# Ordering an expert stage's tiles by batch, and running each batch's last stage among the tiles, in a two-layer attention and mixture-of-experts kernel

## The chip, the cores and the metric

One core of a Trainium2 chip runs the whole program as one launch. The metric is device time in microseconds (us) of that core, the median of several executions. The engines are named as the profile names them: PE (TensorE), DVE (VectorE), ACT (ScalarE), POOL (GpSimd) and SP (SyncE, which issues most transfers). Each engine takes its instructions in the order in which they are written; a wait on a semaphore holds everything behind it on that engine.

## The reference, cut to what matters

The input holds 8 batches of 512 tokens with 128 features.

```python
x = x + layernorm(causal_attention(layernorm(x)))         # one head of 128
h = layernorm(x)
h = h + narrow_attention(rmsnorm(h)) @ w_up               # 16 heads of 4: "res" in the kernel
t = rmsnorm(h)
gate = two largest of softmax(t @ router_w), made to sum to 1
y = sum over the two chosen experts e of gate[e] * (silu(t @ w1[e]) * (t @ w3[e])) @ w2[e]
out = x + layernorm(h + y)                                # the last stage
```

There are 8 experts with 256 hidden features. 4096 tokens with two choices each make 8192 rows for the experts.

## The kernel before, in words

The first part is a software pipeline over the 8 batches (stages a, p, m and f, their order on each engine written out by hand). Its last stage, f, routes a batch: DVE finds the two experts of each token, PE counts how many earlier tokens chose the same expert (step `f_rank`, with `sel_before` holding the counts of all earlier batches), and POOL scatters each token's row to HBM with indirect DMAs (`f_send`), into `token_rows`, where each expert has a region of its own. Within a region rows lie in the order of the tokens, so by batch. Along with its 128 features a row carries its destination and its gate.

Then come the tables (L1485 to L1514). From the number of rows of each expert DVE works out, for each of 71 tiles of 128 rows, which expert it belongs to and at which row of `token_rows` it begins: all tiles of expert 0, then those of expert 1, and so on. SP meanwhile sends padding rows behind each region. PE runs matmuls on ones (`keep_warm`, L734) to bridge the time.

The expert stage is a pipeline over the 71 tiles, unrolled; `tile_steps` calls each engine's `tile_step` for step numbers n of -2 to 71. In step n the engines do, each in this order:

- SP: loads the rows of tile n+2 (L704) into one of 8 buffers. It runs some ten tiles ahead of its use.
- PE: turns the rows of tile n+2 (L974), hidden layer of n+1 (L980), turns the gated hidden layer of n (L987), output layer of n-1 (L996).
- ACT: copies the turned rows of n+2 (L1107), silu of n+1 (L1113), copies the turned hidden layer of n (L1118).
- DVE: `take_dest` of n+2 (two copies of one column, L1520 and L1521), `gated` of n+1 (L1526), `result` of n-1 (L1531, from PSUM, times the gate).
- POOL: `send_result` of n-1: waits for DVE's result of that tile, then scatters its rows with one indirect DMA to `result_rows` in HBM (L1212).

After all tiles SP waits for all scatters (L717) and loads the two result rows of every token, batch by batch, into SBUF (L721), in the place where the experts' weights were. Then the last stage runs over the batches: POOL adds the two rows (`add_pair`, L1220), DVE adds `res` (L1557) and takes mean and variance (L1246 to L1253), POOL takes the reciprocal root by a power (L1232), DVE places the shift (`place_norm`, L1550), ACT normalises in four instructions (L1132), DVE adds `x1` (`finish`, L1545), SP stores (L725).

Of the kernel before, what the change touches and what calls it, by code (L numbers as in the profile page):

```python
# [32 lines left out]
P = 128  # L33
# [226 lines left out]

KZ_WORDS = 2 * G * R * T // 2
# [66 lines left out]
def program(nc, x, wq_a, wk_a, wv_a, wo_a, g1, g2, w_down, wq_b, wk_b, wv_b, w_up, router_w,  # L328
            w1, w2, w3, cos_a, sin_a, cos_b, sin_b, ident_f, future, future_t, first_slot, region_at,
            full_tiles, tile_numbers, up_to, result_at, before, padding, out):  # L330
    with ExitStack() as ctx:
        def sb(name, shape, dt=F32):
            return ctx.enter_context(nc.sbuf_tensor(name, shape, dt))
# [4 lines left out]
        def sem(name):  # L338
            return ctx.enter_context(nc.semaphore(name))
# [90 lines left out]
        sel_before = sb("sel_before", [P, NT, NE], BF16)  # L430
# [5 lines left out]
        def carve(tensor, shapes):  # L436
            views, at = [], 0
            for shape in shapes:
# [11 lines left out]
        (x_rows, x_T, silu, hid, hid_T, y_rows, gate_col, le, le2, cmp, full_sb, up_to_sb,  # L450
         chosen, tiles_of, tiles_to, pad_f, pad_uf, numbers_sb, tile_e, tile_first, tile_row, row_uf, expert_uf) = carve(
            pT[:, :, :, :].rearrange("p a s t -> p (a s t)"),
            [[BUFS, ROW], [2, D], [2, F], [2, F], [2, F], [BUFS, D], 
             [BUFS], [TILES, NE],
             [TILES, NE], [NE, FULL], [NE, FULL], [NE, NE], *[[NE]] * 5, *[[TILES]] * 6])
        yin = kz[:, :, :, :, :].rearrange("p a g r t -> p (a g r t)").bitcast(F32)\
            .rearrange("p (b n t d) -> p b n t d", b=NB, n=TOP, t=NT)
        pad_u, row_u, expert_u = (v.bitcast(U32) for v in (pad_uf, row_uf, expert_uf))
# [34 lines left out]
        tables_done = sem("tables_done")  # L493
        pads_done = sem("pads_done")
# [148 lines left out]
        def _(sp):  # L643
# [41 lines left out]
            for dst, src in ((full_sb, full_tiles), (numbers_sb, tile_numbers), (up_to_sb, up_to)):  # L685
                sp.dma_start(dst, src).then_inc(tables_in, 16)
# [20 lines left out]
            def read_rows(first, count):  # L707
                rows.update(enumerate(read_table(sp, row_u, first, count, NE * REGION + (SPARE - 1) * P), first))
# [9 lines left out]
            for b in range(NB):  # L718
                for n in range(TOP):
                    at = n * NTOK + b * T  # L720
                    sp.dma_start(yin[:, b, n, :, :], result_rows[at:at + T, :].rearrange("(p t) d -> p t d", t=NT))\  # L721
                        .then_inc(yin_in[b], 16)
            for b in range(NB):
                sp.wait_ge(final_out, b + 1)
                sp.dma_start(out[b].rearrange("(t p) d -> p t d", p=P), x1[:, b, :, :]).then_inc(out_done, 16)  # L725
            sp.wait_ge(out_done, 16 * NB)

        @block.tensor
        def _(pe):
# [79 lines left out]
            def body(stages, a, p, m, f, ring):  # L809
                for step in steps(stages, "PE"):  # L810
# [122 lines left out]
                    elif step == "f_rank":  # L933
# [10 lines left out]
                        full(ring, step, pe.matmul(bank[:, 0:NT * NE], ones[:, :],  # L944
# [13 lines left out]
            keep_warm(BRIDGE[0])  # L958
            pe.wait_ge(weights_in, 16 * N_WEIGHTS)
            pe.wait_ge(tables_done, 1)  # L960
            for bank in range(4):
                pe.wait_ge(small_free[bank], last_count[bank])
# [3 lines left out]
            def read_experts(first, count):  # L966
                experts.update(enumerate(read_table(pe, expert_u, first, count, NE - 1), first))
# [40 lines left out]
        def _(act):  # L1008
# [110 lines left out]

            def tile_step(s):  # L1120
                for part, tile in ((rows_turned, s + 2), (silu_of, s + 1), (hidden_turned, s)):
                    if tile.exists():
                        part(tile)

            tile_steps(tile_step)

            for b in range(NB):
                par = b % 2
                rstd, shift = ((a_rstd, a_nb), (p_rstd, p_m2))[par]
                act.wait_ge(final_shift, b + 1)  # L1130
                for t in range(NT):
                    last = act.activation(yin[:, b, 1, t, :], yin[:, b, 0, t, :], ACT.Identity, bias=shift[:, t:t + 1],  # L1132
                                          scale=rstd[:, t:t + 1])
                last.then_inc(final_norm, 1)

        @block.gpsimd
        def _(pool):
# [78 lines left out]
            tile_steps(lambda s: send_result(s + -1))  # L1216
            def add_pair(b):

                pool.wait_ge(yin_in[b], 16 * TOP)
                pool.tensor_tensor(yin[:, b, 0, :, :], yin[:, b, 0, :, :],  # L1220
                                   yin[:, b, 1, :, :], ALU.add)\
                    .then_inc(pair_sum, 1)

            add_pair(0)
            for b in range(NB):
                if b + 1 < NB:
                    add_pair(b + 1)
                ve, rstd = ((a_ve, a_rstd), (p_ve, p_rstd))[b % 2]
                pool.wait_ge(final_var, b + 1)
                if b >= 2:  # L1230
                    pool.wait_ge(final_norm, b - 1)
                pool.tensor_tensor(rstd[:, :], ve[:, :], neg_half[:, :], ALU.pow).then_inc(final_pow, 1)  # L1232

        @block.vector
        def _(dve):
# [58 lines left out]
            def place_results():  # L1294

                dve.wait_ge(consts_in, 16 * N_CONSTS)
# [24 lines left out]
            def body(stages, a, p, m, f, ring):  # L1321
                for step in steps(stages, "DVE"):
# [127 lines left out]
                    elif step == "f_at":  # L1450
                        wait(dve, sent, 16 * TOP * NT * f.n)
                        if first(f):
                            place_results()
                            dve.wait_ge(rows_at, 1)
# [6 lines left out]
                    elif step == "f_rank":  # L1461
                        bank = await_job(ring, step)
                        empty(ring, step, dve.tensor_tensor(
# [9 lines left out]
                    elif step == "f_count":  # L1473
                        then(f, dve.tensor_reduce(sel_sum[:, :], sel[:, :, :].rearrange("p t e -> p e t"), AX, ALU.add))
                        then(f, dve.tensor_tensor(sel_before[:, :, :], sel_before[:, :, :],
                                                  sel_sum[:, :].unsqueeze(1).to_broadcast([P, NT, NE]), ALU.add))
# [7 lines left out]

            dve.wait_ge(totals_full, 1)  # L1485
            dve.wait_ge(tables_in, 16 * 3)
            count = 0

            def table(ins):
# [5 lines left out]
            table(dve.tensor_copy(chosen[:, :], wide[:, 0, 0:NE]))  # L1495
            table(dve.tensor_tensor(pad_f[:, :], chosen[:, :], region_sb[:, 0, :], ALU.add))
            dve.tensor_copy(pad_u[:, :], pad_f[:, :]).then_inc(pads_done, 1)
            table(dve.tensor_tensor(cmp[:, :, :], chosen[:, :].unsqueeze(2).to_broadcast([P, NE, FULL]),
                                    full_sb[:, :, :], ALU.is_gt))
            table(dve.tensor_reduce(tiles_of[:, :], cmp[:, :, :], AX, ALU.add))  # L1500
            each = tiles_of[:, :].unsqueeze(1)
            table(dve.tensor_tensor(le[:, 0:NE, :], each.to_broadcast([P, NE, NE]), up_to_sb[:, :, :], ALU.mult))
            table(dve.tensor_reduce(tiles_to[:, :], le[:, 0:NE, :], AX, ALU.add))
            table(dve.tensor_tensor(le[:, :, :], numbers_sb[:, :].unsqueeze(2).to_broadcast([P, TILES, NE]),
                                    tiles_to[:, :].unsqueeze(1).to_broadcast([P, TILES, NE]), ALU.is_ge))
            table(dve.tensor_reduce(tile_e[:, :], le[:, :, :], AX, ALU.add))
            table(dve.tensor_tensor(le2[:, :, :], le[:, :, :], each.to_broadcast([P, TILES, NE]), ALU.mult))
            table(dve.tensor_reduce(tile_first[:, :], le2[:, :, :], AX, ALU.add))
            table(dve.tensor_tensor(tile_first[:, :], numbers_sb[:, :], tile_first[:, :], ALU.subtract))
            table(dve.tensor_scalar(tile_row[:, :], tile_e[:, :], float(REGION // P), None, ALU.mult))  # L1510
            table(dve.tensor_tensor(tile_row[:, :], tile_row[:, :], tile_first[:, :], ALU.add))
            table(dve.tensor_scalar(row_u[:, :], tile_row[:, :], float(P), None, ALU.mult))

            dve.tensor_scalar(expert_u[:, :], tile_e[:, :], float(NE - 1), None, ALU.min).then_inc(tables_done, 1)  # L1514
# [19 lines left out]
            def tile_step(s):  # L1534
                for part, tile in ((take_dest, s + 2), (gated, s + 1), (result, s + -1)):
                    if tile.exists():
                        part(tile)

            tile_steps(tile_step)

            stats = ((a_st, a_mv, a_ve, a_rstd, a_nb), (p_st, p_mv, p_ve, p_rstd, p_m2))

            def finish(b):
                dve.wait_ge(final_norm, b + 1)
                dve.tensor_tensor(x1[:, b, :, :], x1[:, b, :, :], yin[:, b, 1, :, :], ALU.add).then_inc(final_out, 1)  # L1545
# [7 lines left out]
            for b in range(NB):  # L1553
                st, mv, ve, _, _ = stats[b % 2]
                dve.wait_ge(pair_sum, b + 1)
                total = yin[:, b, 0, :, :]
                dve.tensor_tensor(total, total, res[:, b, :, :], ALU.add).then_inc(y_sum, 1)  # L1557
                dve.wait_ge(y_sum, b + 1)
                norm_stats(lambda t: total[:, t, :], st, mv, ve, b + 1, final_stats, final_mean, final_var)
                if b >= 1:  # L1560
                    place_norm(b - 1)
                if b >= 2:
                    finish(b - 2)
            place_norm(NB - 1)
            finish(NB - 2)
            finish(NB - 1)
# [58 lines left out]
```

## Time and profile before

| what | value |
|---|---|
| median of 3 executions | 784.16 us (781.69 to 788.25) |
| the profiled execution | 783.45 us, of which the span from first to last instruction is 781.3 us |
| PE / DVE / ACT / POOL busy, share of the span | 86% / 64% / 50% / 47% |
| mean granted clock of PE | 0.961 |
| expert stage, first to last tile on PE | 616.0 to 741.8 us of the span |
| last stage, from the first load of results to the end | 745.9 to 781.3 us |

The shares are means over stages with different limits: PE is busy for nearly all of the expert stage and not at all in the last stage. Times in rows are us from the start of the span.

### The profile page before, as it was taken

What the parts mean: (1) busy time and instruction counts of PE and PEld (TensorE: products, weight loads), DVE (VectorE), ACT (ScalarE), POOL (GpSimd) and SP (SyncE); (2) the same over time, 40 slices, a digit from 0 to 9 for tenths busy, and PEclk for the clock granted to TensorE, in tenths of its full rate; (3) what the DMA queues carried; (4) which work ended last, traced back from release to release, by engine and by line L of the source; (5) the groups of instructions that cost most, each with busy time, mean ns of one, the idle gap of its engine ahead of it and who ended that gap; (6) DMA issues with size and microseconds to landing.
All of it is one profiled execution on the core that took longest, in us unless ns stands there. A gap on an engine that the chain in (4) does not pass through costs nothing.

```text
span 781.3 us, 15432 instructions
## 1 busy us (share of the span) xinstructions
PE 670.7 (86%) x4941; PEld 400.5 (51%) x4994; DVE 500.4 (64%) x1616; ACT 393.9 (50%) x791; POOL 366.1 (47%) x406
## 2 busy tenths in 40 slices
PE   7998799999899799899989988979879899999900
PEld 3544455566456456546646644545534366666600
DVE  5254866968878787786776877677705244444456
ACT  1233266576457467446645645644521265655415
POOL 6053272282564467339247442630134155555565
PEclk9999999999999999999999999999999999999955
DMA  6101001001001000100100100010025332322163
GB/s 179 42 1 29 0 1 29 1 1 29 29 1 29 21 8 2 48 8 2 31 25 2 28 22 8 18 39 1 1 67 159 76 81 79 81 76 71 46 239 94
DMA packets 38009, 33.28 MB, mean 43 GB/s; under 512 B 6384, under 2 KB 33072, under 8 KB 37920
## 3 DMA queue, kind: packets, MB, share of 16 engines
q1 hardware_dynamic: 33616, 23.39, 11.1%
q0 software_dynamic: 4320, 8.92, 3.5%
q8 instruction: 45, 0.74, 0.4%
q14 instruction: 28, 0.23, 0.1%
HBM read 17.09 MB, written 12.01 MB: 37 GB/s over the span
## 4 chain that ended last, share of the span: by engine, by line
PE 56%; DVE 19%; POOL 10%; issue 7%; ACT 3%; another core or an unknown queue 2%; DMA 1%; SPq 1%; DVEq 0%; ACTq 0%; POOLq 0%
PE wide L980 8%; DVE nmax L1265 6%; PE small L804 5%; PE small L759 5%; PE wide L779 5%; PE wide L734 4%; PE small L996 4%; PE small L791 3%; PE small L821 3%; PE small L850 2%; PE small L763 2%; PE small L987 2%; PE wide L784 2%; DVE a_st L1246 2%
## 5 line engine op out<-in xcount | busy, mean ns | idle before, releaser
L1265 DVE TENSOR_REDUCE nmax<-small 128x1 f32<-128x512 f32 (+3 forms) x352 | 216.7, 637 | 61.9 <-PE small L763 43.5
L1078 ACT ACTIVATE pT<-wide 128x1024 f32<-128x1024 f32 x160 | 159.1, 1022 | 70.8 <-PE wide L784 56.5
L759 PE MATMUL small<-kz,qT 128*128 128x256 bf16 (+3 forms) x503 | 120.8, 301 | 17.4 <-DVE nmax L1265 12.6
L1194 POOL DMA_INDIRECT token_rows<-m_row,place_u x64 | 63.1, 986 | 121.9 <-DVE place_u L1471 85.4
L779 PE MATMUL wide<-qT,kz 128*128 128x128 bf16 (+3 forms) x493 | 93.2, 300 | 11.2 <-DVE qT L1412 9.6
L1212 POOL DMA_INDIRECT result_rows<-pT,dest x71 | 68.2, 960 | 67.3 <-issue 36.9
L804 PE MATMUL small<-pT,v_pad 128*5 128x512 f32 (+3 forms) x1024 | 81.1, 458 | 6.1 <-ACT oT_g L1012 5.0
L734 PE MATMUL wide<-ones 128*128 128x512 bf16 x314 | 80.0, 394 | 3.0 <-issue 1.9
L763 PE MATMUL small<-future_sb,idb 128*128 128x128 bf16 (+2 forms) x327 | 76.6, 234 | 0.6
L980 PE MATMUL wide<-kz,pT 128*128 x142 | 74.8, 609 | 1.7 <-ACT pT L1107 1.7
L759 PEld LDWEIGHTS small<-kz,qT 128*128 128x128 bf16 x512 | 43.5, 98 | 50.9 <-DVE nmax L1265 26.5
L1526 DVE TENSOR_TENSOR pT<-pT,wide 128x256 f32<-128x256 f32 x71 | 29.9, 421 | 60.5 <-ACT pT L1113 52.9
L779 PEld LDWEIGHTS wide<-qT,kz 128*128 128x128 bf16 x512 | 43.4, 98 | 44.3 <-issue 10.5
L1140 POOL TENSOR_TENSOR a_rstd<-a_ve,neg_half 128x4 f32<-128x4 f32 x16 | 16.6, 1037 | 88.3 <-DVE a_ve L1253 87.5
L804 PEld LDWEIGHTS small<-pT,v_pad 128*5 128x5 f32 x1024 | 25.4, 90 | 59.4 <-issue 50.0
L1012 ACT ACTIVATE oT_g<-small 128x512 f32<-128x512 f32 x32 | 19.0, 593 | 71.0 <-PE small L804 65.0
L784 PE MATMUL wide<-future_T,idb 128*128 128x128 bf16 (+1 forms) x320 | 54.6, 253 | 0.0
L734 PEld LDWEIGHTS wide<-ones 128*128 128x128 bf16 x314 | 30.7, 101 | 38.2 <-issue 10.6
L1107 ACT ACTIVATE pT<-wide,g_sb 128x128 f32<-128x128 f32 x71 | 26.2, 368 | 36.4 <-PE wide L974 27.7
L1113 ACT ACTIVATE pT<-wide 128x256 f32<-128x256 f32 x71 | 27.2, 384 | 33.3 <-PE wide L980 31.4
L996 PE MATMUL small<-kz,pT 128*128 x284 | 43.5, 276 | 0.1
L987 PEld LDWEIGHTS small<-idf,pT 128*128 128x128 f32 x142 | 20.1, 142 | 38.0 <-issue 24.0
(200 smaller groups left out, 1262.8 us busy)
## 6 DMA issues: line engine op xcount, KB each, us to landing
pT<-token_rows SPq DMA_DIRECT2D x71, 65.0 KB
kz<-k_all SPq DMA_DIRECT2D x32, 128.0 KB, 2.4
kz<-result_rows SPq DMA_DIRECT2D x16, 256.0 KB, 5.3
x<-L_attn_x SPq DMA_DIRECT2D x8, 256.0 KB, 3.9
kz<-L_ffn_w SPq DMA_DIRECT2D x2, 1024.0 KB, 7.2
out<-x SPq DMA_DIRECT2D x8, 256.0 KB, 2.2
result_rows<-pT,dest POOLq DMA_INDIRECT x71
token_rows<-m_row,place_u POOLq DMA_INDIRECT x64
```

Source lines behind the costliest of these rows:

```text
L734: pe.matmul(wide[:, 1, T:2 * T], ones[:, :], ones[:, :].unsqueeze(1).to_broadcast([P, NT, P]), start=True, stop=True)
L759: pe.matmul(bank[:, at:at + keys], qT1[:, m.parity, g, tile * P:(tile + 1) * P], kz[:, m.parity, g, r, 0:keys], start=(r == r0), stop=Fals ...
L763: last = pe.matmul(diagonal, idb[:, :], future_sb[:, 0:heads, :], start=False, stop=True, skip_group_check=True)
L779: pe.matmul(bank[:, at:at + T - tile * P], kz[:, m.parity, g, r, tile * P:(tile + 1) * P], qT2[:, g % 2, tile * P:T], start=(at % T == 0), ...
L784: last = pe.matmul(diagonal, idb[:, :], future_T[:, 0:n, :] if n > 1 else future_T[:, 0, :], start=False, stop=True, skip_group_check=True)
L804: last = pe.matmul(bank[32 * r:32 * r + HD + 1, k * P:T], v_pad[:, m.parity, k, g * R + r, :], probs, start=(k == 0), stop=(k == NT - 1), ...
L980: pe.matmul(wide[:, tile.half, 0:T], x_T[:, tile.half, :], w13[:, e, :], start=True, stop=True).then_inc(h_full, 1)
L996: last = pe.matmul(small[:, 2 + tile.half, 0:D], hid_T[:, tile.half, h * P:(h + 1) * P], w2_sb[:, e, h, :], start=(h == 0), stop=(h == FH ...
L1078: act.activation(pT[:, g % 2, s, :], wide[:, w % 2, :], ACT.Exp, scale=SCALE_B)\
L1194: pool.indirect_dma_start(token_rows[:, :], bass.IndirectOffsetOnAxis(ap=place_u[:, n, t:t + 1], axis=0), m_row[:, n, t, :], None).then_in ...
L1212: pool.indirect_dma_start(result_rows[:, :], bass.IndirectOffsetOnAxis(ap=dest[:, tile.buf:tile.buf + 1], axis=0), y_rows[:, tile.buf, :], ...
L1265: ins = dve.tensor_reduce(nmax[:, tile, g * R + r0:g * R + r0 + heads], bank[:, 0:heads * (tile + 1) * P].rearrange("p (h k) -> p h k", h= ...
```

## The change

Two things change together.

1. The order of the tiles. A tile now belongs to the batch of its first row, and all tiles that begin in batch 0 come first (by expert among themselves), then those of batch 1, and so on. For this the count of rows by batch and expert is kept (`totals`, one more small DVE copy in `f_rank`), and the tables are worked out from it by another chain of DVE instructions: one lane per tile, so that two PE transposes and a DVE copy turn the result into one row, from which SP and PE read as before. Two of the three table inputs are no longer loaded.
2. The last stage. After the first 8(b+1)+7 tiles all rows of batch b are done. So the last stage of batch b is put into the tile steps, each part at a fixed lag after that number of tiles; parts whose step number is past 71 follow after the tiles. The result rows are loaded into buffers of the first part that are free by then, since the weights are still in use.

Each engine's part of step n goes to these places: on SP, POOL behind the tile's own instruction; on ACT between the copy of turned rows and silu; on DVE between `take_dest` and `gated`. Bodies of the moved parts are unchanged but for DVE's statistics (split in two steps) and ACT's four instructions (one in each of four steps).

```diff
+LOAD_AT, PAIR_AT, SUM_AT, MEAN_AT, POW_AT, SHIFT_AT, NORM_AT, OUT_AT, STORE_AT = 7, 4, 5, 8, 9, 10, 11, 15, 23
+def tiles_before_end_of(b):
+    return NE * (b + 1) + NE - 1
+def due(n, lag):
+    for b in range(NB):
+        if tiles_before_end_of(b) + lag == n:
+            return b
+    return None
+def last_steps(body):
+    for n in range(TILES + 1, tiles_before_end_of(NB - 1) + STORE_AT + 1):
+        body(n)
...
 sync
-            tile_steps(lambda s: load_rows(s + 2), read_rows)
-            for i in range(BUFS):
-                sp.wait_ge(y_out[i], 16 * len(range(i, TILES, BUFS)))
+            def load_results(b):
+                for i in range(BUFS):
+                    sp.wait_ge(y_out[i], 16 * len(range(i, tiles_before_end_of(b), BUFS)))
                 for n in range(TOP):
...
+            def batch_step(n):
+                if due(n, STORE_AT) is not None:
+                    store(due(n, STORE_AT))
+                if due(n, LOAD_AT) is not None:
+                    load_results(due(n, LOAD_AT))
+            def tile_step(s):
+                load_rows(s + 2)
+                batch_step(s.n)
...
 tensor
+            pe.wait_ge(tiles_placed, 1)
+            for n in range(2):
+                last = pe.transpose(small[0:1, 0, n * P:n * P + TILES], tile_at[0:TILES, n:n + 1], idf[0:TILES, 0:TILES])
+            last.then_inc(tiles_read, 1)
             pe.wait_ge(weights_in, 16 * N_WEIGHTS)
             pe.wait_ge(tables_done, 1)
...
 scalar
+            def normalise_results(b, t):
+                rstd, shift = ((a_rstd, a_nb), (p_rstd, p_m2))[b % 2]
+                if t == 0:
+                    act.wait_ge(final_shift, b + 1)
+                act.activation(yin[b][:, 1, t, :], yin[b][:, 0, t, :], ACT.Identity, bias=shift[:, t:t + 1],
+                               scale=rstd[:, t:t + 1]).then_inc(final_norm, 1)
...
             def tile_step(s):
+                if (s + 2).exists():
+                    rows_turned(s + 2)
+                batch_step(s.n)
+                for part, tile in ((silu_of, s + 1), (hidden_turned, s)):
...
 gpsimd
-            tile_steps(lambda s: send_result(s + -1))
             def add_pair(b):
                 pool.wait_ge(yin_in[b], 16 * TOP)
...
+            def batch_step(n):
+                if due(n, PAIR_AT) is not None:
+                    add_pair(due(n, PAIR_AT))
+                if due(n, POW_AT) is not None:
+                    invert(due(n, POW_AT))
+            def tile_step(s):
+                send_result(s + -1)
+                batch_step(s.n)
...
 vector
                     elif step == "f_rank":
                         bank = await_job(ring, step)
+                        dve.tensor_copy(totals[:, f.n, :], bank[:, NT * NE:(NT + 1) * NE])
...
+            def add_results(b):
+                dve.wait_ge(pair_sum, b + 1)
+                dve.tensor_tensor(yin[b][:, 0, :, :], yin[b][:, 0, :, :], res[:, b, :, :], ALU.add).then_inc(y_sum, 1)
...
             def place_norm(b):
                 _, mv, _, rstd, shift = stats[b % 2]
                 dve.wait_ge(final_pow, b + 1)
...
+            def batch_step(n):
+                if due(n, SUM_AT) is not None:
+                    add_results(due(n, SUM_AT))
+                for half in range(2):
+                    if due(n, SUM_AT + 1 + half) is not None:
+                        half_stats(due(n, SUM_AT + 1 + half), half)
+                if due(n, MEAN_AT) is not None:
+                    mean_and_var(due(n, MEAN_AT))
+                if due(n, SHIFT_AT) is not None:
+                    place_norm(due(n, SHIFT_AT))
+                if due(n, OUT_AT) is not None:
+                    finish(due(n, OUT_AT))
+            def tile_step(s):
+                if (s + 2).exists():
+                    take_dest(s + 2)
+                batch_step(s.n)
+                for part, tile in ((gated, s + 1), (result, s + -1)):
+                    if tile.exists():
+                        part(tile)
+            tile_steps(tile_step)
+            last_steps(batch_step)
```

## Rows read from the trace of the kernel before

**Rows 1.** Windows: PE, PEld, DVE, ACT, POOL busy; clock, DMA share, GB/s.
```profile
640.00:680.00 40.00, 39.20 (x215) 26.35 (x214) 19.31 (x96) 24.48 (x72) 23.05 (x24) 1.00 0.30 80
744.00:782.00 38.00, 0.00 (x0) 0.00 (x0) 23.86 (x96) 13.18 (x32) 22.23 (x17) 0.50 0.50 168
```

**Rows 2.** Timeline, one tile step: start, duration, engine, line; idle before, its releaser.
```profile
643.53 0.42 DVE L1526 TENSOR_TENSOR pT<-pT,wide 128x256 f32<-128x256 f32 x1 [0.83 <-ACT pT L1113]
...
643.87 0.35 DVE L1531 TENSOR_SCALAR pT<-small,pT 128x128 f32<-128x128 f32 x1
...
644.55 0.38 PE L987 MATMUL small<-idf,pT 128*128 128x128 f32 x2
...
644.75 0.38 ACT L1113 ACTIVATE pT<-wide 128x256 f32<-128x256 f32 x1 [0.49 <-PE wide L980]
...
644.97 0.96 POOL L1212 DMA_INDIRECT result_rows<-pT,dest  x1 [0.68 <-issue]
```

**Rows 3.** Timeline, expert stage, a send that waited for its result.
```profile
658.14 0.34 DVE L1531 TENSOR_SCALAR pT<-small,pT 128x128 f32<-128x128 f32 x1
...
659.24 0.96 POOL L1212 DMA_INDIRECT result_rows<-pT,dest  x1 [1.86 <-DVE pT L1531]
```

**Rows 4.** Timeline of POOL in the first part, around two scatters.
```profile
205.57 1.05 POOL L1140 TENSOR_TENSOR a_rstd<-a_ve,neg_half 128x4 f32<-128x4 f32 x1 [0.71 <-issue]
...
273.52 0.96 POOL L1194 DMA_INDIRECT token_rows<-m_row,place_u  x1 [0.31 <-DVE a_xn L1257]
274.51 1.29 POOL L1164 TENSOR_TENSOR x<-x,a_xn 128x512 f32 x1
```

**Rows 5.** Chain that ended last, from the last scatter on: start, us, what.
```profile
743.55 2.23 DMA result_rows<-pT,dest
746.31 2.90 DMA kz<-result_rows
749.29 1.27 POOL kz L1220
...
768.55 0.61 DVE kz L1557
769.18 0.89 DVE a_st L1246 x4
...
770.16 0.39 DVE a_mv L1250 x4
770.58 0.17 DVE a_ve L1253
...
773.71 1.65 ACT kz L1132 x4
...
777.05 0.69 DVE x L1545
```

**Rows 6.** Timeline of the last stage: a power on POOL beside DVE.
```profile
756.47 0.69 DVE L1557 TENSOR_TENSOR kz<-kz,res 128x512 f32<-128x512 f32 x1
756.54 1.49 POOL L1232 TENSOR_TENSOR p_rstd<-p_ve,neg_half 128x4 f32<-128x4 f32 x1
```

**Rows 7.** Group of powers in the first part: count, busy, mean ns, idle.
```profile
L1140 POOL TENSOR_TENSOR a_rstd<-a_ve,neg_half 128x4 f32<-128x4 f32 x16 | 16.6, 1037 | 88.3 <-DVE a_ve L1253 87.5
```

**Rows 8.** Timeline of PE: instructions that began after a gap.
```profile
19.47 0.66 PE L791 MATMUL small<-idf,a_work 128*128 128x128 f32 x4 [2.22 <-DVE a_work L633]
...
615.98 0.33 PE L974 MATMUL wide<-idf,pT 128*128 128x128 f32 x1 [1.68 <-DMA pT<-token_rows]
...
697.10 0.30 PE L974 MATMUL wide<-idf,pT 128*128 128x128 f32 x1 [1.48 <-issue]
```

**Rows 9.** Windows behind the gap that ended at 615.98 (columns as above).
```profile
617.50:621.00 3.50, 3.50 (x9) 1.70 (x8) 0.83 (x4) 2.39 (x5) 0.00 (x0) 0.51 0.52 121
621.00:624.50 3.50, 3.50 (x19) 2.22 (x18) 1.65 (x9) 2.28 (x8) 0.77 (x1) 1.00 0.19 46
```

**Rows 10.** Timeline of DVE: the tables' last instruction.
```profile
606.24 0.30 DVE L1514 TENSOR_SCALAR pT<-pT 128x71 uint32<-128x71 f32 x1
```

More of the change, by code:

```diff
@@ L707, in read_rows @@
             def read_rows(first, count):
[L708 removed]
+                rows.update(enumerate(read_table(sp, read_u, first, count, NE * REGION + (SPARE - 1) * P), first))
             sp.wait_ge(pad_in, 16 * NE)
@@ L1125, in _ @@
             tile_steps(tile_step)
[L1127 to L1134, printed above, removed]
+            last_steps(batch_step)
         @block.gpsimd
@@ L1532, in result, with half_stats, mean_and_var @@
                                   gate_col[:, tile.buf:tile.buf + 1], None, ALU.mult).then_inc(y_free, 1)
[L1534 to L1539, printed above, removed]
-            stats = ((a_st, a_mv, a_ve, a_rstd, a_nb), (p_st, p_mv, p_ve, p_rstd, p_m2))
-            def finish(b):
-                dve.wait_ge(final_norm, b + 1)
-                dve.tensor_tensor(x1[:, b, :, :], x1[:, b, :, :], yin[:, b, 1, :, :], ALU.add).then_inc(final_out, 1)
+            stats = ((a_st, a_mv, a_ve, a_rstd, a_nb), (p_st, p_mv, p_ve, p_rstd, p_m2))
+            def add_results(b):
+                dve.wait_ge(pair_sum, b + 1)
+                dve.tensor_tensor(yin[b][:, 0, :, :], yin[b][:, 0, :, :], res[:, b, :, :], ALU.add).then_inc(y_sum, 1)
+            def half_stats(b, half):
+                st = stats[b % 2][0]
+                if half == 0:
+                    dve.wait_ge(y_sum, b + 1)
+                for t in range(half * NT // 2, (half + 1) * NT // 2):
+                    last = dve.bn_stats(st[:, t, :], yin[b][:, 0, t, :])
+                last.then_inc(final_stats, 1)
+            def mean_and_var(b):
+                st, mv, ve, _, _ = stats[b % 2]
+                dve.wait_ge(final_stats, 2 * (b + 1))
+                for t in range(NT):
+                    last = dve.bn_aggr(mv[:, t, :], st[:, t, :])
+                last.then_inc(final_mean, 1)
+                dve.wait_ge(final_mean, b + 1)
+                dve.tensor_scalar(ve[:, :], mv[:, :, 1], EPS, None, ALU.add).then_inc(final_var, 1)
             def place_norm(b):
@@ L1551, in place_norm, with finish, batch_step @@
                                          op0=ALU.mult, op1=ALU.mult).then_inc(final_shift, 1)
[L1553 to L1566, printed above, removed]
+            def finish(b):
+                dve.wait_ge(final_norm, NT * (b + 1))
+                dve.tensor_tensor(x1[:, b, :, :], x1[:, b, :, :], yin[b][:, 1, :, :], ALU.add).then_inc(final_out, 1)
+            def batch_step(n):
+                if due(n, SUM_AT) is not None:
[16 more added lines that the diff above has]
+                        part(tile)
+            tile_steps(tile_step)
+            last_steps(batch_step)
 def tables():
```

121 lines of the change are left out of this document (73 added, 48 removed).

## The prediction

> **What bounds the kernel now.** I read the windows by stage first, since the shares of the whole span mix stages. In the expert stage PE is busy 39.2 of 40 us and its clock is full; in the last stage PE does nothing, and DVE, POOL and ACT hand one batch after another to each other [rows 1]. So the expert stage is bound by PE, a tile each 1.64 us (a scatter of 0.96 and 0.68 between scatters [rows 2]), and the last stage is a tail of its own with one batch's latency at each end. The timeline of one tile shows what room the other engines have: DVE idles 0.83 us ahead of `gated`, ACT 0.49 ahead of silu, and PE begins L987 at 644.55, 0.60 after `gated` ended at 643.95 [rows 2]. The last view is the order of things inside a step, because the change adds waits: DVE's result of a tile ends at 644.22, and POOL's scatter for it begins only at 644.97 [rows 2]. That delay is no queue: a scatter that stood waiting began 0.76 after the result it waited for had ended (658.48 to 659.24) [rows 3].
>
> **What leaves the tail.** After the last scatter the change has one batch left instead of eight. I build its chain from the rows of before. Scatter begun at 743.55, landed 745.78, both loads landed 749.21 [rows 5]: kept, with the same pair of loads first in the queue. Pair 1.27, so 750.56; sum 0.61 to 0.72, so 751.3; statistics 0.89, 752.2 [rows 5]. `finish` of batch 6 stands in DVE's list between the statistics and the means of batch 7: 0.61 more, 752.8. Means and variance with two short gaps 0.75 (0.39 and 0.17 busy) [rows 5]: 753.5. Power 1.04 [rows 7]: 754.6. Shift 0.2: 754.8. ACT 1.65: 756.5. `finish` 0.69 and its wait: 757.2 [rows 5]. Before, the last `finish` ended at 777.74 and the span at 781.3, 3.5 us for the store; so the new end is 760.8, and 20.5 us go. If POOL's power took 1.49 as in the tail now [rows 6], it would be 20.1.
>
> **What the moved parts cost among the tiles.** Most fit their room. `add_results` and `finish` are 0.61 to 0.69, half of the statistics 0.45, means and variance 0.75, each in DVE's 0.83 [rows 2, 5]. In one step per batch half of the statistics of b and `finish` of b-1 meet: 1.1 us, which makes `gated` some 0.3 late, inside the 0.60 before L987. One ACT instruction is 0.41 (1.65 by four) in 0.49. SP waits for a batch's last scatter ahead of its loads, and behind it in SP's list stand the loads of later tiles; SP runs ten tiles ahead, stands still for about three steps, and the next load is wanted some five steps later. Loads of 0.5 MB and the store go beside a DMA share of 0.30 [rows 1]. I cost all of this at nothing; the cover is the ten tiles and the idle 0.7 of the DMA engines, and a load that came late would hold POOL's pair (a rival below). POOL itself has 0.37 us free per tile (a second scatter can begin 0.31 behind the first [rows 4], where 0.68 stand now), 3 us per batch against 1.27 and 1.04 added: just enough.
>
> **The two waits that don't fit.** In step n DVE's batch part stands right behind `take_dest`, two copies of one column, so DVE reaches it about 0.1 us after its result of tile n-2. POOL's batch part stands behind `send_result`. `add_pair` is due at lag 4 and `add_results` at lag 5, the very next step: DVE comes to the wait when the result that POOL's scatter of lag 4 needs has only just been made. From the rows, with the result ending at 644.22: scatter 644.97 to 645.93 [rows 2]; the pair 0.03 behind it (274.51 after 274.48 [rows 4]) with 1.26, to 647.22; DVE's sum from 647.25, `gated` behind it from 647.86 to 648.28; L987 at 648.33. Undisturbed, L987 would begin at 644.55 + 1.64 = 646.19. Behind the waiting DVE instruction stand `gated` of the next tile, for which PE waits, and the result after that, for which POOL waits; nothing else can run ahead, since the hidden layers have two buffers. So PE loses 2.14 us per batch. The same holds for the power at lag 9 and `place_norm` at lag 10: scatter to 645.93, power 1.04 [rows 7] to 647.00, shift, `gated` 647.10 to 647.52, L987 at 647.57: 1.39 us.
>
> By the step numbers (batch b ends at tile 8b+15) the sum stands among the tiles for batches 0 to 6 (n = 20 to 68), the shift for batches 0 to 5 (n = 25 to 65). 7 x 2.14 + 6 x 1.39 = 15.0 + 8.3 = 23.3 us. This is the lower end if the waits hold. The upper: one row shows 0.71 between a scatter and what POOL does next, not 0.03 [rows 4]; 13 x 0.68 more is 32.2. I take 23.3, since the 0.03 is the row with a tensor_tensor of 512 right behind a scatter.
>
> The power is taken at 1.04 and not at the tail's 1.49, because in these six steps DVE stands waiting, whereas in the tail a DVE sum had begun 0.07 before it [rows 6]. The Trainium skill, page SBUF — State Buffer, section "SBUF: two separate sides", says the same as a rule: a DVE operation with two SBUF inputs and a GpSimd operation share a port that is locked for a whole instruction, and the later one waits. By it the power would wait to 757.16 and end at 758.2; the row ends at 758.03, so the trace agrees within 0.2. If the power were slowed among the tiles as well, 6 x 0.45 = 2.7 would be added.
>
> **PE's clock.** New gaps of 2.1 us on PE can take its granted clock down. In the trace nine gaps of PE last 1.67 to 2.34; behind six of them, the first being that before 19.47, a stretch at the lower level of 1.2 GHz begins; behind the twelve between 0.9 and 1.55, such as that before 697.10, none does [rows 8]. Behind the gap before 615.98 the clock is 0.51 for 3.5 us, in which 9 matmuls begin, against 19 in the next 3.5 [rows 9]: 1.7 us of work lost. So 7 x 6/9 x 1.7 = 7.9 us for the sums and nothing for the shifts (gaps of 1.4). Bounds: 0 (two of the three long gaps without a fall stood between unbroken stretches of matmuls, as the new ones would) and 13 x 1.7 = 22.
>
> **The small terms.** The copy in `f_rank`: 0 to 8 x 0.2 = 1.6 us (a DVE instruction on a few elements lasts 0.17 [rows 5]), by how often DVE is the bound there; I take a third, 0.5. The tables: the old chain ended at 606.54 [rows 10]; my estimate of the new 17 steps, by the durations of the old ones of like size, is that they end at 605.9, and two transposes and a copy make it 607.5. PE then reads and warms for about 8 us, to 615.2, and the first tile's rows come at 615.98 [rows 8] whatever the tables do, because SP still sends padding. So nothing; without that cover 0.9, and the shorter gap before the first tile could save its 1.7.
>
> **The sum**, against the profiled execution's 783.45 (0.7 below the median of 784.16, whose runs spread from 781.69 to 788.25; about 1% either way can't be told from no change): 783.45 - 20.5 + 23.3 + 7.9 + 0.5 = 794.65, so 794.6.
>
> **The rivals.**
> 1. The change works as its lags intend: the last stage hides and no wait holds PE. 783.45 - 20.5 + 0.5 = 763.5. For it: each part's own time fits the room of its engine. Against: the 0.76 before each scatter and the 0.96 in it [rows 2, 3], all ahead of the pair in POOL's list. It would need POOL's pair to be done when DVE comes to it. The point that decides is 20 us over thirteen waits, 1.5 each on the mean: below that the change gains. Chance 0.15; another 0.05 for waits of half the size, about 775.
> 2. The waits hold, but PE's clock doesn't fall, or falls once or twice: 786.7 to 790, no measurable change. For it: full clock behind the gap before 697.10, the one long gap inside the expert stage [rows 8]. Against: that gap was shorter than 2.1. Chance 0.22.
> 3. More of it: the gap behind each scatter 0.71 and a fall at each wait: 783.45 - 20.5 + 32.2 + 22 + 0.5 = 817.6. Chance 0.05.
> 4. The results' loads come late: issued about 3.2 after the batch's last result, landing 3.3 later alone [rows 5], 6.5 in all, while POOL reaches the pair 4 x 1.64 + 1.75 = 8.3 after it. If traffic doubles the loads' 3.3, the pair is 1.5 late and DVE with it: 7 x 1.5 more, 805. Chance 0.08.
>
> The forecast itself, with three or more falls, has the other 0.45. It is the likeliest, and its own range is 791 to 801.
>
> **Range and chances.** From 779 to 808: it holds the forecast, rivals 2 and 4, and leaves out rival 1 with its half case and rival 3. Faster by over 1% (below 776.3): rival 1 with its half case, 0.20. Slower by over 1% (above 792): the forecast but for its lower edge, and rivals 3 and 4: 0.55. Within 1%: the rest, 0.25.
>
> **What would show it.** After: DVE idle before the sum (released by POOL's pair) 7 times about 2.9 us, and before the shift (released by the power) 6 times about 2.5; PE idle before L987 by about 2.1 and 1.4 in the steps after n = 20, 25, 28, 33 and so on; the clock below 1 in the expert stage; the stretch from the first to the last tile about 31 us longer than now (126); the end 17 us after the last scatter began. The prediction is wrong if DVE's wait for the pair is well under 1 us, which would mean that POOL is ahead of where I place it, or if the clock reads 1.00 throughout.

## The result, and the profile after

The change makes the kernel slower: 813.63 us on the median (808.13 to 819.0, 10 runs) against 783.18 (780.51 to 788.25, 10 runs), a ratio of 1.039 (95% interval 1.035 to 1.043). The forecast was 794.6 in a range to 808; its direction was right, and 19 us were missing. The profiled execution took 817.3, its span 815.4.

The first thing to read is where along the span the time goes. Four marks on PE cut both traces alike (us, from the timelines; the last column is the best version, below):

| stretch | before | after | three edits |
|---|---|---|---|
| start to the totals' matmul | 599.9 | 605.0 | 604.6 |
| totals to first tile (tables) | 16.1 | 25.4 | 17.2 |
| first tile to last matmul (expert stage) | 125.8 | 165.9 | 128.5 |
| last matmul to the end (tail) | 39.5 | 19.0 | 21.6 |
| span | 781.3 | 815.4 | 771.8 |

The tail gave its 20.5 back. The expert stage took 40.1 longer, and the view of PE's waits in it has two lines that before it had not, or had small. Columns: who waited for whom, us in total, times, longest.

```profile
PE small L1035 <- DVE pT L1610: 23.8, 14, 3.2
PE wide L1022 <- issue: 10.5, 2, 5.4
```

The same view of the kernel before, whose L974 is the L1022 of after:

```profile
PE wide L974 <- issue: 2.3, 2, 1.5
```

The first line is the wait that was forecast. The timeline of after at the first batch's sum (start, duration, engine, line; idle before):

```profile
666.38 0.96 POOL L1267 DMA_INDIRECT result_rows<-pT,dest  x1 [0.68 <-issue]
...
667.37 1.27 POOL L1274 TENSOR_TENSOR a_p_sb<-a_p_sb 128x512 f32<-128x512 f32 x1
...
668.68 0.69 DVE L1622 TENSOR_TENSOR a_p_sb<-a_p_sb,res 128x512 f32<-128x512 f32 x1 [2.93 <-POOL a_p_sb L1274]
669.29 0.41 DVE L1610 TENSOR_TENSOR pT<-pT,wide 128x256 f32<-128x256 f32 x1
...
669.75 0.44 PE L1035 MATMUL small<-idf,pT 128*128 128x128 f32 x2 [1.99 <-DVE pT L1610]
...
676.04 0.45 PE L1022 MATMUL wide<-idf,pT 128*128 128x128 f32 x1 [5.36 <-issue]
```

Read it downwards: scatter, pair 0.03 behind it, DVE idle 2.93 for the pair, `gated` behind the sum, PE idle 1.99 for `gated`. Where DVE ran freely before [rows 2], it stands. The last row is the second line of the waits, and no part of the forecast: PE idle 5.36 with no releaser shown, at the step where it reads the next group of experts from the table. The register loads themselves stand in the view of one line, `read_table`'s (count: shortest/median/longest ns). Before:

```profile
L570 PEldq TENSOR_LOAD <-pT x3: 1642/1835/2272, 606.6 to 694.7; - x3
```

After:

```profile
L602 SPq TENSOR_LOAD <-pT x4: 738/1474/1890, 605.9 to 714.5; - x4
L602 PEldq TENSOR_LOAD <-pT x3: 5567/5754/5861, 616.6 to 731.4; - x3
```

PE's three loads, of the same number of words, take three times as long; SP's, from the same row of the table, don't. What such a gap costs besides itself is in the windows of after (us, then PE, PEld, DVE, ACT, POOL busy, clock, DMA share, GB/s):

```profile
640.00:668.00 28.00, 27.76 (x153) 18.50 (x151) 12.87 (x64) 17.66 (x52) 16.96 (x18) 1.00 0.37 102
670.00:676.00 6.00, 0.68 (x6) 0.49 (x4) 1.58 (x10) 0.38 (x1) 1.95 (x2) 0.64 0.12 34
676.00:686.00 10.00, 9.96 (x38) 6.42 (x39) 3.05 (x17) 4.48 (x13) 2.63 (x3) 0.71 0.08 21
...
695.00:699.00 4.00, 3.93 (x14) 2.77 (x15) 2.89 (x14) 1.46 (x4) 2.17 (x2) 0.57 0.26 66
```

Undisturbed, PE begins 5.5 matmuls per us (153 in 28); in the 10 us behind the load's gap it begins 38 instead of 55, so 3 us of work are lost at the lower level, 1.2 GHz. Behind a sum's gap (695 to 699) it is 14 instead of 22, 1.4 us. The lower level stands behind both boundary loads, but behind only two of the seven sums' waits. The windows cut off the ends of the slow stretches; the distance from one tile's L1035 to the next, 1.64 us undisturbed, takes them in:

```profile
695.07 0.44 PE L1035 MATMUL small<-idf,pT 128*128 128x128 f32 x2 [1.99 <-DVE pT L1610]
...
698.01 0.63 PE L1035 MATMUL small<-idf,pT 128*128 128x128 f32 x2
...
700.10 0.38 PE L1035 MATMUL small<-idf,pT 128*128 128x128 f32 x2
```

Two tiles there take 2.94 and 2.09, so 1.8 are lost. Behind the other fall, the sum's wait that ended at 757.56, it is 1.4, and behind the two loads, their gaps taken off, 3.2 and 3.4: 9.8 us in all.

Ahead of the first tile, DVE's and PE's timelines of after:

```profile
605.03 0.17 PE L1001 MATMUL wide<-sel_before,ones 128*128 128x8 bf16 x1
...
611.11 0.15 DVE L1595 TENSOR_SCALAR pT<-pT 128x1 f32<-128x1 f32 x1
611.53 0.29 PE L1007 MATMUL small<-idf,pT 71*1 71x71 f32 x2
616.19 0.29 DVE L1597 CAST pT<-small 1x142 uint32<-1x142 f32 x1 [4.92 <-remote]
622.54 8.09 PE L778 MATMUL wide<-ones 128*128 128x512 bf16 x26 [10.72 <-issue]
630.47 0.38 PE L1022 MATMUL wide<-idf,pT 128*128 128x128 f32 x2
```

The chain of DVE's table instructions ends 6.2 behind the totals (forecast 6.0). But the copy of the transposes' result begins 4.4 behind their modelled end (611.82), after a wait for which the profile names no engine ("remote"); the load takes 5.86 instead of 1.84, and the 26 warm matmuls, now at the lower level, take 8.09 instead of 5.77.

The tail, in the chain that ended last (answers to [rows 5]):

```profile
797.99 0.96 POOL L1267 DMA_INDIRECT result_rows<-pT,dest  x1 [0.30 <-issue]
...
803.64 1.26 POOL L1274 TENSOR_TENSOR qT<-qT 128x512 f32<-128x512 f32 x1 [3.63 <-DMA qT<-result_rows]
804.94 0.69 DVE L1622 TENSOR_TENSOR qT<-qT,res 128x512 f32<-128x512 f32 x1 [4.72 <-POOL qT L1274]
...
810.63 0.69 DVE L1649 TENSOR_TENSOR x<-x,qT 128x512 f32<-128x512 f32 x1 [1.72 <-ACT qT L1172]
```

One batch is left behind the last scatter, and the span ends 17.4 after that scatter began; 17 was forecast.

### The profile page after: what moved, and what is told of

Its sections match the earlier page's. It is cut to its first block, busy times and chain, and to the rows that moved or that the text cites. A ratio compares the mean times of both kernels' runs of the same rounds, so it can differ in the third digit from the quotient of the medians.

```text
span 815.4 us, 15477 instructions
## 1 busy us (share of the span) xinstructions
PE 686.7 (84%) x4943; PEld 407.8 (50%) x4996; DVE 498.0 (61%) x1635; ACT 395.1 (48%) x791; POOL 363.9 (45%) x406
## 4 chain that ended last, share of the span: by engine, by line
PE 48%; DVE 18%; issue 14%; POOL 14%; ACT 3%; another core or an unknown queue 2%; DVEq 0%; POOLq 0%; ACTq 0%
PE small L848 6%; PE small L803 6%; DVE nmax L1328 5%; POOL result_rows L1267 5%; PE wide L823 5%; PE wide L778 5%; PE small L835 4%; PE small L865 3%; PE small L807 3%; PE small L894 2%; PE wide L828 2%; PE wide L1028 2%; DVE a_xn L1320 2%; PE small L1044 1%
## 5 line engine op out<-in xcount | busy, mean ns | idle before, releaser
L778 PE MATMUL wide<-ones 128*128 128x512 bf16 x314 | 82.5, 404 | 11.8 <-issue 10.7
L1028 PE MATMUL wide<-kz,pT 128*128 x142 | 78.4, 636 | 0.4 <-ACT pT L1155 0.4
L1035 PEld LDWEIGHTS small<-idf,pT 128*128 128x128 f32 x142 | 19.9, 149 | 68.6 <-DVE pT L1610 42.3
L1035 PE MATMUL small<-idf,pT 128*128 128x128 f32 x142 | 29.5, 291 | 23.9 <-DVE pT L1610 23.8
L1044 PE MATMUL small<-kz,pT 128*128 x284 | 46.7, 291 | 0.0
```

What stands on the lines that cost most here:

```text
L778: pe.matmul(wide[:, 1, T:2 * T], ones[:, :], ones[:, :].unsqueeze(1).to_broadcast([P, NT, P]), start=True, stop=True)
L1028: pe.matmul(wide[:, tile.half, 0:T], x_T[:, tile.half, :], w13[:, e, :], start=True, stop=True).then_inc(h_full, 1)
L1044: last = pe.matmul(small[:, 2 + tile.half, 0:D], hid_T[:, tile.half, h * P:(h + 1) * P], w2_sb[:, e, h, :], start=(h == 0), stop=(h == FH ...
```

## The experiments

The theory at the start, for the 34 us between the profiles: DVE's waits with the clock behind two of them 27, PE's slow register loads with the clock behind two of them 18, a late signal ahead of the copy 4 to 5, `f_rank` with the scatter of the first part 5, less the tail's 20.5. Rivals: the loads are slow because of their surroundings; POOL is the bound; the tile order itself costs. Ratios are to the kernel before, run on the same chip beside each.

**1. PE's half of the table one word further on.**

```diff
-[2 * TILES]
+[2 * (TILES + 1)]
-read_table(pe, read_u, TILES + first, count, NE - 1)
+read_table(pe, read_u, TILES + 1 + first, count, NE - 1)
```

> Theory A (word address): in the kernel after, PE's three register loads from the table take 5.86, 5.75 and 5.57 us, where before they took 1.84, 1.64 and 2.27, because PE's half of the one-row table begins at word 71, an odd word, so that its loads begin at no multiple of 8 bytes. Here PE's half begins at word 72, nothing else changes. A expects loads of 1.6 to 2.3 us again, PE's gaps ahead of L1022 at the two group boundaries 0.8 and 1.5 instead of 5.36 and 5.17, the half-clock stretches behind them gone, the first tile 3 to 4 us earlier: 8.25 + 5 + 3.5, so some 800 us on the median against 813.6. Theory B (the loads are slow because of what else touches the table or the memory at that time, or because the table now sits in one row beside SP's half): the loads stay at 5.5 to 5.9 and the time at 813.

801.28 us, ratio 1.022 (1.017 to 1.027). Its loads, and PE's waits in its expert stage:

```profile
L602 PEldq TENSOR_LOAD <-pT x3: 1628/1823/2104, 617.6 to 724.0; - x3
```

```profile
PE small L1035 <- DVE pT L1610: 23.7, 14, 3.1
PE wide L1022 <- issue: 2.9, 2, 1.7
```

One word of address gives 12.3 us back, and DVE's waits stay as they were: theory A. The lower level of the clock isn't gone, though the expectation had it so; in this kernel it stands behind four of the sums' waits. Its windows:

```profile
667.50:674.50 7.00, 6.00 (x16) 3.68 (x17) 2.07 (x15) 1.93 (x6) 2.70 (x3) 0.53 0.15 40
688.00:691.50 3.50, 3.50 (x14) 2.36 (x13) 2.57 (x11) 1.52 (x4) 2.11 (x2) 0.55 0.30 83
725.50:729.00 3.50, 2.77 (x6) 1.53 (x7) 0.51 (x1) 0.75 (x2) 1.03 (x2) 0.56 0.42 123
746.00:749.50 3.50, 3.50 (x12) 2.21 (x11) 2.65 (x15) 1.50 (x4) 1.94 (x2) 0.55 0.38 101
```

Against 5.5 a us, 48 matmuls in 17.5 us are 8.8 us behind; 1.7 of it is PE's idle time, so the clock takes 7.0 in these windows. By the distances of L1035 it takes 8.8 (3.4, 1.8, 1.9 and 1.8), against 9.8 before the edit. The places are the same four in both kernels: behind the second and the fifth sum, and at the two group boundaries, where the gap of a load stands close behind the wait of the first and of the fourth sum.

**2. The same in the other direction: the kernel before with its table of experts one word further on.**

```diff
-*[[TILES]] * 6])
+*[[TILES]] * 5, [TILES + 1]])
+expert_uf = expert_uf[:, 1:TILES + 1]
```

> The kernel before with PE's table of experts moved by one word of 4 bytes, so that its loads begin at an odd word; nothing else changes. Theory A (word address alone makes a load slow): PE's three register loads take 5.5 to 5.9 us instead of 1.84, 1.64 and 2.27, PE's gaps at the two group boundaries grow from 0.8 and 1.5 to above 5, and the time from 783.2 to some 795, with a half-clock stretch behind each. Theory B (it takes the new kernel's surroundings as well): loads as before, 783.

798.73 us, ratio 1.019 (1.014 to 1.024). Its loads, and PE's longest wait:

```profile
L571 PEldq TENSOR_LOAD <-pT x3: 5591/5873/6030, 605.5 to 704.1; - x3
```

```profile
PE wide L975 <- issue: 9.8, 2, 5.0
```

The word address alone makes the loads slow, with nothing else of the change in the kernel.

**3. Longer lags.**

```diff
-LOAD_AT, PAIR_AT, SUM_AT, MEAN_AT, POW_AT, SHIFT_AT, NORM_AT, OUT_AT, STORE_AT = 7, 4, 5, 8, 9, 10, 11, 15, 23
+LOAD_AT, PAIR_AT, SUM_AT, MEAN_AT, POW_AT, SHIFT_AT, NORM_AT, OUT_AT, STORE_AT = 7, 4, 7, 10, 11, 14, 15, 19, 27
```

> Theory A (the waits of the prediction): DVE's wait for the pair and for the power hold PE by 2.0 and 1.3 us, 7 and 6 times, because DVE's step is due in the step behind POOL's. Here the sum is due three tiles behind the pair instead of one, the shift three behind the power instead of one, everything later by two to four tiles. A expects the gaps of PE ahead of its hidden-layer turn gone (at most 0.5 left), the expert stage from first to last tile 24 to 27 us shorter (165.9 to some 140), the end no more than 1 us later, since after the last tile all parts follow one another anyway: some 788 us. Rival B (POOL or the transfers are the bound: the last stage's POOL work doesn't fit beside the scatters): the waits move to other lines, and the stage stays within 10 us of 166: 805 or more.

791.43 us, ratio 1.011 (1.006 to 1.016): 22.2 us back. The first batch's sum in its timeline, then PE's waits:

```profile
664.59 1.27 POOL L1274 TENSOR_TENSOR a_p_sb<-a_p_sb 128x512 f32<-128x512 f32 x1
...
665.44 0.42 DVE L1610 TENSOR_TENSOR pT<-pT,wide 128x256 f32<-128x256 f32 x1 [0.83 <-ACT pT L1161]
...
666.16 0.68 DVE L1622 TENSOR_TENSOR a_p_sb<-a_p_sb,res 128x512 f32<-128x512 f32 x1
```

```profile
PE wide L1022 <- issue: 9.8, 2, 5.0
...
PE small L1035 <- DVE pT L1610: 1.7, 4, 1.0
```

The pair ends at 665.86 and DVE comes to it at 666.16 without a wait; 1.7 us of PE's 23.8 are left. POOL isn't the bound. The tail is 2 us longer (20.95), one more than expected.

**4. Warm matmuls behind the transposes of the table.** Edit: `keep_warm(12)` behind the second transpose.

> The kernel after with 12 matmuls of keep_warm put behind PE's two transposes of the table. After the transposes end (611.82) DVE begins to copy their result only at 616.19. Theory A (the transposes' signal reaches DVE late because PE falls idle behind them): with PE going on, DVE's copy begins within 0.5 us of the transposes' end, the tables are done 3.5 to 4 us earlier, and so is the first tile: some 809.5 us. Rival B (DVE itself is late, or what it waits for is another engine's): DVE's copy stays some 4.4 us behind the transposes, and the time stays at 813 or grows by what the matmuls delay.

815.1 us, ratio 1.041 (1.036 to 1.046). Its PE and DVE:

```profile
610.50 0.29 PE L1007 MATMUL small<-idf,pT 71*1 71x71 f32 x2
610.63 2.75 PE L778 MATMUL wide<-ones 128*128 128x512 bf16 x12
```

```profile
615.16 0.29 DVE L1598 CAST pT<-small 1x142 uint32<-1x142 f32 x1 [4.95 <-remote]
```

The copy is as late as before, though PE went on for 2.6 us behind the transposes: that PE falls idle isn't the reason.

**5. Edits 1 and 3 together.**

> The two edits that each gave time back, together: PE's table at word 72 and the longer lags. If the two costs are independent, as theory A of both earlier runs has it, the gains add: 813.6 - 12.3 - 22.2 = 779, and the ratio to the kernel before is 0.994. Rival: they share a cost (the fallen clock behind the register loads also took time that the waits of DVE would otherwise have taken), so that less than the sum comes back: 784 or more. PE's gaps ahead of L1035 and L1022 at most 1.5 us throughout, the clock 1.00 from the first tile's end on, expert stage 126 to 130 us as before the change.

778.37 us (771.26 to 780.21), ratio 0.989 (0.986 to 0.993): the two gains add up, and the change is now a gain of 1.1%.

**6 to 8. What the late copy waits for.** Edits: 15 instead of 30 matmuls in the first `keep_warm` (`BRIDGE`); the transposes over 128 rows instead of 71; `sp.wait_ge(tables_done, 1)` ahead of SP's padding. The last two change no result.

> The kernel after with 15 matmuls of keep_warm instead of 30 ahead of PE's transposes of the table. In all four kernels so far DVE's copy begins 4.3 to 4.4 us behind the transposes' modelled end, and 11.1 us behind the totals. Theory A (PE really works off its warm matmuls later than their modelled ends, so that the transposes stand behind a queue): with 15 fewer the copy comes within 1 us of the transposes, some 4 us earlier. Rival B (the delay belongs to the transposes themselves): 4.4 us again behind them. Rival C (it belongs to something outside PE that ends some 11.1 us behind the totals, such as SP's issue of padding or POOL's last scatters): the copy again 11.1 us behind the totals, wherever the transposes end.

> The kernel after with the two transposes of the table over 128 rows instead of 71 (128x1 to 1x128; the further columns aren't used). Theory A (it is the shape of 71 rows that makes the transposes' signal late): DVE's copy follows within 0.5 us. Rivals (a queue of warm matmuls, SP or POOL): the copy stays 4.3 to 4.4 us behind them.

> The kernel after with SP's padding issued only when the tables are done. SP's last padding issue began 0.02 to 0.1 us before the transposes' signal in all four kernels. Theory A (SP's issues, or the padding's traffic, hold the signal): DVE's copy comes within 0.5 us of the transposes, 4 us earlier. Rival B (PE alone): 4.4 us behind them as before. The first tile comes some 8 us later either way, since the loads stand behind the padding in SP's list, so the time itself says nothing.

With 15 warm matmuls (PE, then DVE):

```profile
610.16 0.28 PE L1007 MATMUL small<-idf,pT 71*1 71x71 f32 x2 [2.94 <-issue]
```

```profile
610.48 0.29 DVE L1597 CAST pT<-small 1x142 uint32<-1x142 f32 x1 [0.47 <-issue]
```

The copy follows the transposes at once, 6.7 behind the totals instead of 11.1, and the first tile comes 20.8 behind the totals instead of 25.4 (810.69 us, one run). With 128 rows nothing changes (819.99; copy at 11.1). With the padding late the copy comes 9.15 behind the totals, between the two, so that both A and C of the expectation seem to hold a part:

```profile
613.83 0.29 DVE L1598 CAST pT<-small 1x142 uint32<-1x142 f32 x1 [2.93 <-remote]
```

**9. `f_rank`'s part alone, in the kernel before.**

```diff
-full(ring, step, pe.matmul(bank[:, 0:NT * NE], ones[:, :],
+full(ring, step, pe.matmul(bank[:, 0:(NT + 1) * NE], ones[:, :],
+dve.tensor_copy(totals[:, f.n, :], bank[:, NT * NE:(NT + 1) * NE])
```

> The kernel before with nothing of the change but f_rank's part: the counts of earlier batches in eight columns more of PE's last matmul, and DVE's copy of them. In eight profiles with this part the totals on PE come at 602.7 to 608.3 us (mean 605.2), in two without it at 599.9 and 598.8. Theory A (this part costs 5 us): totals near 605 and 5 us on the median, 790. Theory B (the prediction's term: the copy of 0.17 us costs 0.5 in all, and the rest is a difference of the memory layout or the scatter of single runs): totals at 599 to 601 and within 2 us of the kernel before.

786.83 us, ratio 1.0033 (1.0000 to 1.0065): 2.6 us, between 0 and 5.1, so neither theory quite. The totals' mark of its one profile is 607.9, so single marks scatter by more than this cost.

**10. All three edits.** Edits 1, 3 and `BRIDGE = (15, 26)`.

> All three edits together: PE's table at word 72, the longer lags, and 15 instead of 30 warm matmuls ahead of the transposes. The two first gave 778.4. With the queue gone the tables are done 4.4 us earlier and the loads of 1.8 follow; expected: the first tile 16 to 17.5 us behind the totals instead of 21.4, and 774 on the median, ratio to the kernel before 0.985. Rival: the first tile's rows wait for SP's padding, which ends some 12 us behind the totals, so that 2 us or less come back: 776 or more.

769.30 us (767.28 to 773.68), ratio 0.983 (0.979 to 0.987): the fastest of all, 14.7 us below the kernel before beside it (783.96). PE's waits in its expert stage:

```profile
PE wide L1028 <- ACT pT L1155: 3.4, 4, 1.2
PE wide L1022 <- issue: 2.3, 2, 1.5
PE small L1035 <- DVE pT L1610: 1.5, 3, 1.0
```

**11. The tile order alone.** Edit 1, and lags of 57, 57, 58, 61, 62, 63, 64, 68, 70.

> The kernel after with PE's table at word 72 and every part of the last stage put off until after the tiles (lags of 57 and more), so that only the order of the tiles and the tables are left of the change. Theory A (the prediction's terms: moving the last stage gives 20.5 in the tail and costs only what its waits cost): the stage of the tiles takes 126 to 128 us, the tail from the last matmul to the end 39 to 41 as before the change, the whole 797 to 801. Rival B (the order of the tiles costs something itself, such as scatters into one batch's rows at once or loads of rows just written): the stage takes 132 or more with PE waiting for rows.

814.77 us. The expert stage took 124.4 us (125.8 before the change), so the order itself costs nothing there; in the best version, with its 128.5, the last stage's parts among the tiles still cost some 4. The tail took 66.1, not the 39 to 41 that I expected, for a reason of the experiment: with a fixed lag each batch's store stands ahead of a later batch's loads in SP's list, as SP's waits of the tail show, and the batches follow one another some 7.8 us apart.

```profile
SPq L756 <- DVE x L1649: 68.3, 8, 26.8
```

**12. Word 74 instead of 72.** Edit 10 with `TILES + 3` for `TILES + 1`.

> The kernel of the three edits with PE's table at word 74 instead of 72, so that its loads begin at a multiple of 8 bytes and not of 16. If 8 bytes suffice, the loads take 1.6 to 2.3 us; if it takes 16, they take 5.6 to 5.9 as at the odd words 71 and 33.

784.32 us (one run):

```profile
L602 PEldq TENSOR_LOAD <-pT x3: 5642/5836/5944, 607.4 to 707.5; - x3
```

A multiple of 8 bytes isn't enough. (The expectation's word 33 is a slip: experiment 2 moves the table by one word, to 36 and 4 bytes past a multiple of 64.)

**13 and 14. More and fewer warm matmuls.** Edit 10 with `BRIDGE` of 45 and of 22.

> The kernel of the three edits with 45 warm matmuls ahead of the transposes of the table instead of 15. With 30 DVE's copy began 11.1 us behind the totals in seven kernels, with 15 as soon as the table was there (6.7). Theory A (PE works the warm matmuls off at about 11.1/30 = 0.37 us each, slower than the 0.216 at which their records follow one another): the copy 45 x 0.37 = 16.7 us behind the totals. Theory B (they run at 0.216, and a long run of them leaves the transposes' signal late by a fixed 4.4): 45 x 0.216 + 0.3 + 4.4 = 14.4.

> The same with 22 warm matmuls. Theory A (0.37 us each): the copy 22 x 0.37 = 8.2 us behind the totals. Theory B (0.216 each and a fixed 4.4 behind a long run): the transposes begin when the table is there, 6.4 behind the totals, and the copy at 11.1. If 22 is no queue at all: 6.7.

With 45 the transposes begin 9.74 behind the totals and the copy 11.24; with 22 the copy comes at 6.69, as with 15 (776.75 and 770.45 us, one run each). Both theories fall: were the warm matmuls slow, 45 would give 16.7, and with a fixed delay 14.4. With 45, in PE's and DVE's timelines:

```profile
604.55 0.17 PE L1001 MATMUL wide<-sel_before,ones 128*128 128x8 bf16 x1
...
614.29 0.29 PE L1007 MATMUL small<-idf,pT 71*1 71x71 f32 x2
```

```profile
615.79 0.29 DVE L1597 CAST pT<-small 1x142 uint32<-1x142 f32 x1 [5.03 <-PE small L1007]
```

What holds: if PE comes to the transposes straight from its warm matmuls (30 or 45), the signal waits for a moment 11.1 us behind the totals; if PE stood idle ahead of them (15 or 22), it doesn't. SP's last issue of padding begins 10.96 to 11.12 behind the totals in all of these kernels but the one with the late padding. There the signal came at 9.15, when POOL's last scatter had ended (8.97). Which of the two holds PE's signal, and why an idle PE escapes it, stays open.

## Why the prediction was wrong

**The step that failed** is the one on the tables: "PE then reads and warms for about 8 us ... whatever the tables do ... So nothing; without that cover 0.9". It took PE's read at its old length, and the two later reads, at the group boundaries, had no term at all. They cost 12.3 us on the median (experiment 1; 13.2 by the two ratios). In the two profiles it is 13.6: 4.3 ahead of the first tile and 9.3 in the expert stage, where PE's idle time at the two boundaries falls from 10.5 to 2.9 and the clock's loss from 9.8 to 8.8. Without this cost the kernel takes 801.28, 6.7 above the forecast. That the address had changed was readable from the change: SP's and PE's halves were put into one row of two times 71 words, so PE's begins at word 71. That an address can make a load slow no row of before showed; experiments 1 and 2 do.

**The same step's second miss** is the copy, forecast to end 1.6 behind the last table instruction and seen to end 5.2 behind it. Fewer warm matmuls give back 4.7 us of the first tile's mark in one profile, and 4.5 in the medians (ratio 0.989 to 0.983, two intervals that overlap a little). Why the copy is late stays open. The cover, SP's padding, had only the 1.7 of PE's wait for rows [rows 8] to give.

**DVE's waits** were right in mechanism, place, number and size: 7 of 1.99 to 3.16 and 6 of 1.24 to 1.70 on PE, 23.6 for the thirteen against 23.3, and 22.2 back without them. The longest, 3.16, stood where POOL had two scatters to send ahead of the pair. The pair stood 0.03 behind the scatter, as taken, not 0.71. The powers among the tiles took 1.04 us each (six of them), as taken, since DVE stood waiting for each; so the lock on a shared port that the Trainium skill, page SBUF — State Buffer, section "SBUF: two separate sides", states had nothing to hold up there, and no run here shows it among the tiles.

**The clock** took 3.2 us behind the sums' waits of after (two falls of seven) instead of 7.9, and 6.6 behind the slow loads, where no term stood. With fast loads it fell at the same four places and took 8.8, so that the term had about the right size for the kernel that the forecast had in mind. In part that is luck: two of the four falls stand at group boundaries, of which the forecast took no account. With the waits gone as well (experiment 10) the stage from 625 to 749 reads 1.00.

**The tail** gave 20.5, as forecast, step by step. **`f_rank`** costs 2.6 (0 to 5.1) and not 0.5.

**The rivals.** Rival 3 (817.6) comes near the measured time for reasons that did not occur: no gaps of 0.71, no fall at each wait. Rival 1, the lags working as intended, is what the longer lags give. Rival 2's condition, at most two falls, holds behind the sums' waits of after; the falls at the boundaries come on top. Late loads (rival 4) were not seen: POOL's pair followed its scatter at 0.03.

From the median of after: 813.6 less 12.3 (loads), 22.2 (waits) and 4.5 (copy) is 774.6; the three edits measured 769.3 beside a kernel before of 784.0, so some 5 us less than the parts leave, about the scatter of these medians.

## What to carry to other kernels

Where a kernel packs tables that engines read into registers, count the words in front of each read: an address is part of the change, and the price is paid at every read. Where one engine's step is put one step behind another's in a software pipeline, lay out from the timeline when the second engine comes to it: three steps of distance instead of one cost 2 us at the end and gave 24 in the stage. An edit that loses can hold a gain under costs that have nothing to do with its idea; undo those one by one before the idea is dropped.

## What the runs showed of the hardware that was not expected

- PE's register loads of the table took 1.6 to 2.5 us from byte addresses that are multiples of 16 (0, 16, 32 or 48 past a multiple of 64), and 5.6 to 6.0 from all others tried (12 and 44; 4 and 36; 24 and 56, which are multiples of 8). The addresses are counted in the order of the program's buffers, with the buffer that holds the tables taken to begin at a multiple of 64. SP's loads began at multiples of 16 in all of them, so they show nothing on this.
- A signal from PE came up to 4.4 us after the modelled end of its matmuls, where a long run of matmuls stood straight before them, and at once where PE had been idle for 1.4 us or more. The modelled ends of PE's rows don't show it; the idle time of the engine that waits does.
